# First layer, group norm and paired-head attention of an eight-core transformer stack: biases off TensorE, no zero products before x1, and products of one shape put side by side

## What was changed

It touches everything up to the output projection of layer 1, and nothing behind it.

- Layer 0: the one-row bias matmuls and the zero products are gone; z0 and v0 come from one matmul of 160 columns per half, and VectorE adds the biases, which now arrive broadcast in `in_b` (160 more columns of 128 rows), while it moves them out of PSUM. The transposes of the query features go ahead of the key-value product.
- Zero products before q and k: 4+4+2+2 before x1 are gone; 6 and 6 after the transposes of w0 and after the group sum become 5 and 7.
- Group norm: `gst`, `x1c` and `xn` are written by scalar_tensor_tensor instead of tensor_tensor or tensor_scalar.
- Attention: q and k stacks lie in two PSUM banks of their own, two pairs at a time, and the stacks of pairs 2 and 3 are made after the first maxima and scores. The order goes by pair of heads: four max_scores/scores products, two subtractions, then the values of one pair with all four column groups of 32 in turn. The maxima have three PSUM banks instead of four, the transposed scores four instead of three.
- The bias of the values is added to the attention output at its copy, the bias of the projection to x1 (`x1p`, a new ScalarE pass); the one-row matmuls for both are gone. The late heads are ordered by half of the tokens, and the fold products for a later layer all follow the projection.

```diff
-        Z0_BANK, V0_BANK, KV_BANK, SPQT_BANK, W0_BANK, W0T_BANK, GN_BANK = 0, 1, 2, 3, (4, 5), 6, 7
-        QK_BANK, STACK_BANK, V_BANK = (1, 0), (2, 3, 4, 5), 6
-        S1_BANK, ST1_BANK = (0, 1, 2, 3), (4, 5, 6)
-        U1_BANK, UT_BANK, LATE_BANK, AT_BANK, TOK_BANK = 7, 4, 2, (3, 6), (0, 1)
-        M_BANK = (4, 5, 2)
+        ZV_BANK, KV_BANK, SPQT_BANK, W0_BANK, W0T_BANK, GN_BANK = (0, 1), 2, 3, (4, 5), 6, 7
+        QK_BANK, STACK_BANK, V_BANK = (1, 0), (2, 3), 7
+        S1_BANK, ST1_BANK = (0, 1, 6), (4, 5, 2, 3)
+        U1_BANK, UT_BANK, LATE_BANK, AT_BANK, TOK_BANK = 7, 6, (0, 1), (4, 5), (2, 3)
+        M_BANK = (4, 5, 7)
...
-            keep_clock(4, GN_BANK)
-            pe.wait_ge(loaded["row"], 16)
-            pe.matmul(PS[:, Z0_BANK, 0:NCH * 2 * M0], ones[0:1, :],
-                      row[:, R_Z0:R_Z0 + 2 * M0].unsqueeze(1).to_broadcast([1, NCH, 2 * M0]), start=True, stop=False)
-            pe.matmul(PS[:, V0_BANK, 0:NCH * C], ones[0:1, :],
-                      row[:, R_V0:R_V0 + C].unsqueeze(1).to_broadcast([1, NCH, C]), start=True, stop=False)
             pe.wait_ge(loaded["a"], 16)
             for c in range(NCH):
-                i = pe.matmul(PS[:, Z0_BANK, 2 * M0 * c:2 * M0 * c + 2 * M0], x_in[:, P * c:P * c + P], in_a[:, A_Z:A_Z + 2 * M0],
-                              start=False, stop=(c == NCH - 1))
-            i.then_inc(z0_ready, 1)
-            for c in range(NCH):
-                i = pe.matmul(PS[:, V0_BANK, C * c:C * c + C], x_in[:, P * c:P * c + P], in_a[:, A_V:A_V + C],
-                              start=False, stop=(c == NCH - 1))
-            i.then_inc(v0_ready, 1)
-            keep_clock(4, GN_BANK)
-
+                i = pe.matmul(PS[:, ZV_BANK[c], 0:2 * M0 + C], x_in[:, P * c:P * c + P], in_a[:, A_Z:A_Z + 2 * M0 + C],
+                              start=True, stop=True)
+            i.then_inc(zv_ready, 1)
+
+            pe.wait_ge(loaded["b"], 16)
+            pe.wait_ge(sp_done, 1)
+            for c in range(NCH):
+                i = pe.transpose(PS[0:M0, SPQT_BANK, P * c:P * c + P], sp_t[:, c, M0:2 * M0], ident)
+            i.then_inc(spqt_ready, 1)
             pe.wait_ge(consts_ready, 2)
             pe.wait_ge(v0_done, 1)
-            pe.wait_ge(sp_done, 1)
             for c in range(NCH):
                 i = pe.matmul(PS[0:M0, KV_BANK, 0:C + 1], sp_t[:, c, 0:M0], v0[:, c, :], start=False, stop=(c == NCH - 1))
             i.then_inc(kv_ready, 1)
-            pe.wait_ge(loaded["b"], 16)
-            for c in range(NCH):
-                i = pe.transpose(PS[0:M0, SPQT_BANK, P * c:P * c + P], sp_t[:, c, M0:2 * M0], ident)
-            i.then_inc(spqt_ready, 1)
-            keep_clock(2, GN_BANK)
             pe.wait_ge(kvs_done, 1)
             pe.wait_ge(spq_done, 1)
             for c in range(NCH):
                 pe.matmul(PS[:, W0_BANK[c], 0:C + 1], spq[:, P * c:P * c + P], kvs[:, :], start=True, stop=True).then_inc(w0_ready, 1)
-            keep_clock(2, GN_BANK)
             pe.wait_ge(w0_done, 2)
             for c in range(NCH):
                 i = pe.transpose(PS[:, W0T_BANK, P * c:P * c + P], w0_tok[:, c, :], ident)
             i.then_inc(w0t_ready, 1)
-            keep_clock(6, W0_BANK[0])
+            keep_clock(5, W0_BANK[0])
             pe.wait_ge(gst_done, 1)
             pe.matmul(PS[:, GN_BANK, 0:G4 * NSTAT], gmat, gst[:, :, :].rearrange("p j s -> p (j s)"), start=True, stop=True).then_inc(gstat_ready, 1)
-
-
-            pe.wait_ge(x1_done, 1)
-            pe.matmul(PS[:, V_BANK, 0:NCH * C], ones[0:1, :], row[:, R_BV1:R_BV1 + C].unsqueeze(1).to_broadcast([1, NCH, C]),
-                      start=True, stop=False)
-            keep_clock(6, W0_BANK[0])
+            keep_clock(7, W0_BANK[0])
...
-                side = part // 2
-                return pe.matmul(PS[:, STACK_BANK[p], T * side:T * side + T],
+                return pe.matmul(PS[:, STACK_BANK[part // 2], T * (p % 2):T * (p % 2) + T],
...
-                if h >= 4:
-                    pe.wait_ge(max1_done, h - 3)
-                elif h == 1:
-
-                    pe.wait_ge(klo_done, 1)
+                if h >= 3:
+                    pe.wait_ge(max1_done, h - 2)
                 p, at = h // 2, stack_rows(h)
-                if h == 2:
-                    pe.wait_ge(stack_dve, 1)
-                elif h % 2 == 0:
-                    pe.wait_ge(stack_act, max(p, 1))
-                for c in range(NCH):
-                    m = pe.matmul(PS[:, S1_BANK[h % 4], T * c:T * c + T], stack[at, p, 0, P * c:P * c + P], stack[at, p, 1, :],
+                pe.wait_ge(stack_act, p + 1)
+                pe.wait_ge(stack_dve, p + 1)
+                for c in range(NCH):
+                    m = pe.matmul(PS[:, S1_BANK[h % 3], T * c:T * c + T], stack[at, p, 0, P * c:P * c + P], stack[at, p, 1, :],
                                   start=True, stop=True)
                 m.then_inc(s1_ready, 1)
...
-            def values(h):
-
-                pe.wait_ge(exp1_done, h + 1)
-                p, i = h // 2, h % 2
+            def values(p):
+
+                if p == 0:
+                    pe.wait_ge(v1_done, 1)
+                pe.wait_ge(exp1_done, 2 * p + 2)
                 for k in range(NCH):
-                    for c in range(NCH):
-                        j = 2 * i + c
-                        m = pe.matmul(PS[VW * j:VW * j + VW, U1_BANK, P * p:P * p + P], v_s[:, k, h, :], p1[:, h % 4, k, P * c:P * c + P],
-                                      start=(k == 0), stop=(k == NCH - 1))
+                    for i in range(2):
+                        for c in range(NCH):
+                            j = 2 * i + c
+                            m = pe.matmul(PS[VW * j:VW * j + VW, U1_BANK, P * p:P * p + P], v_s[:, k, 2 * p + i, :],
+                                          p1[:, (2 * p + i) % 4, k, P * c:P * c + P], start=(k == 0), stop=(k == NCH - 1))
                 m.then_inc(pv1_ready, 1)
...
-            def residual():
-                for c in range(NCH):
-                    pe.matmul(tok_place(c), ones[0:1, :], row[:, R_BP:R_BP + C], start=True, stop=False)
-                    pe.matmul(tok_place(c), x1[:, P * c:P * c + P], ident, start=False, stop=False)
...
             for p in range(2):
-                pick_part(Q_HI, p, q1_hi, True, False)
+                pick_part(Q_HI, p, q1_hi, p == 0, False)
             pe.wait_ge(khi_done, 1)
             for p in range(2):
-                pick_part(K_HI, p, k1_hi, False, False)
+                pick_part(K_HI, p, k1_hi, p == 0, False)
             pe.wait_ge(qlo_done, 1)
             for p in range(2):
-                pick_part(Q_LO, p, q1_lo, False, False)
+                i = pick_part(Q_LO, p, q1_lo, False, p == 1)
+            i.then_inc(stack_ready, 1)
             pe.wait_ge(klo_done, 1)
             for p in range(2):
-                pick_part(K_LO, p, k1_lo, False, True).then_inc(stack_ready, 1)
-            for p in range(2, PAIRS):
-                pick_part(Q_HI, p, q1_hi, True, False)
-                pick_part(K_HI, p, k1_hi, False, False)
-                pick_part(Q_LO, p, q1_lo, False, False)
-                pick_part(K_LO, p, k1_lo, False, True).then_inc(stack_ready, 1)
+                i = pick_part(K_LO, p, k1_lo, False, p == 1)
+            i.then_inc(stack_ready, 1)
+
             max_scores(0)
             max_scores(1)
-            max_scores(2)
-            max_scores(3)
-            for c in range(NCH):
-                i = pe.matmul(PS[:, V_BANK, C * c:C * c + C], xn[:, P * c:P * c + P], wqkv1[:, 2 * C:3 * C], start=False, stop=(c == 1))
-            i.then_inc(pv_ready, 1)
             scores(0)
             scores(1)
-            for h in range(H1):
-                subtract_max(h)
-                if h + 4 < H1:
-                    max_scores(h + 4)
-                if h == 0:
-                    scores(2)
-                else:
-                    if h <= LAST:
-                        values(h - 1)
-                    if h + 2 < H1:
-                        scores(h + 2)
-                if h == 5:
-                    residual()
-            pe.wait_ge(max1_done, 7)
-            values_late(LAST)
-            to_tokens()
+            max_scores(2)
+            pe.wait_ge(stack_act, 2)
+            for p in range(2, PAIRS):
+                pick_part(Q_HI, p, q1_hi, p == 2, False)
+                i = pick_part(Q_LO, p, q1_lo, False, p == PAIRS - 1)
+            i.then_inc(stack_ready, 1)
+            pe.wait_ge(stack_dve, 2)
+            for p in range(2, PAIRS):
+                pick_part(K_HI, p, k1_hi, p == 2, False)
+                i = pick_part(K_LO, p, k1_lo, False, p == PAIRS - 1)
+            i.then_inc(stack_ready, 1)
+            subtract_max(0)
+            for c in range(NCH):
+                i = pe.matmul(PS[:, V_BANK, C * c:C * c + C], xn[:, P * c:P * c + P], wqkv1[:, 2 * C:3 * C], start=(c == 0), stop=(c == 1))
+            i.then_inc(pv_ready, 1)
```

(180 more changed lines are left out.)

16 lines of the change are left out of this document (8 added, 8 removed).

## The program it belongs to

```python
# layer 0: linear attention (softplus features), residual
Q = einsum('bcn,mc->bmn', xf, wq) + bq ;  K = ... wk, bk ;  V = ... wv + bv
gate = (max_n(xf) + mean_n(xf));  V = gate * V
Qf, Kf = softplus(Q)^T, softplus(K)
KV = einsum('bmn,bcn->bmc', Kf, V)
norm = 1 / einsum('bnm,bm->bn', Qf, sum(Kf) + EPS)
x1 = x + gamma * einsum('bnm,bmc,bn->bcn', Qf, KV, norm)
# layer 1: group norm (32 groups), 8-head attention of 16 channels a head, residual
xn = group_norm(x1) * gn_gamma + gn_beta
q, k, v = split(w_qkv @ xn + b_qkv)                  # per head 16 x 256
attn = softmax(q^T k / 4);  a = attn @ v
x = x1 + w_proj @ a + b_proj
# then, untouched by the change: layer norm + single-head attention, layer norm + 8 experts
# (top 2), layer norm + 8-head attention, layer norm + wavelet feed-forward
```

## The kernel as it stood

| what | before |
|---|---|
| median of 2 runs | 107.25 us (106.92 to 107.59) |
| profiled execution, its own time | 105.95 us |
| its span on the slowest core | 103.9 us (102.2 to 103.9 over the cores) |
| PE, DVE, ACT, POOL busy | 93%, 58%, 46%, 23% of the span |
| zero products (line 380), all stages | 112 instructions, 18.3 us |
| x in place on the core | 3.48 us |
| x1 written (line 1030) | ends 13.52 us |
| xn written (line 1049) | ends 19.55 us |
| first q product of layer 1 (line 531) | starts 19.70 us |
| last product of the output projection of layer 1 (line 596) | ends 41.70 us |
| first transpose of the next layer's tokens (line 605) | starts 44.40 us in the chain |

### Its profile

How to read it: one execution, slowest core, us unless ns; L and a number is a source line. 1 busy time by engine, 2 the same in 40 slices (tenths; PEclk the granted TensorE clock), 3 DMA queues, 4 the chain that set the end, 5 groups by cost and what they waited for, 6 DMA issues and landing times.

```text
span 103.9 us, 1931 instructions; the slowest of 8 cores (102.2 to 103.9 us)
## 1 busy us (share of the span) xinstructions
PE 96.3 (93%) x702; PEld 84.3 (81%) x702; DVE 60.1 (58%) x190; ACT 47.6 (46%) x113; POOL 24.1 (23%) x51
## 2 busy tenths in 40 slices
PE   3999958999999999899999999999999999999990
PEld 2877747877666788787789999899999999898880
DVE  5403397467732025826775734477479989778921
ACT  4020201065342242475265755653488787761640
POOL 6414579899990000000000000002300000000000
PEclk9999997699999999999999999999999999999999
DMA  2999999940000000000000000000000000000001
GB/s 60 171 270 310 308 317 344 306 161 0 0 0 0 0 6 0 3 0 3 0 0 6 0 0 0 0 6 0 0 0 0 0 6 0 3 0 0 0 0 50
DMA packets 2058, 6.06 MB, mean 58 GB/s; under 512 B 241, under 2 KB 1025, under 8 KB 1794
## 3 DMA queue, kind: packets, MB, share of 16 engines
q1 hardware_dynamic: 2048, 5.95, 19.0%
q10 hardware_dynamic: 2, 0.00, 0.0%
HBM read 5.82 MB, written 0.13 MB: 57 GB/s over the span
## 4 chain that ended last, share of the span: by engine, by line
PE 87%; DVE 7%; issue 2%; ACT 1%; POOL 1%; DVEq 0%; ACTq 0%; POOLq 0%
PE PS L380 12%; PE PS L678 7%; PE PS L760 4%; PE PS L751 4%; PE PS L772 3%; PE PS L502 3%; PE PS L491 3%; PE PS L483 3%; PE PS L469 2%; PE PS L450 2%; PE PS L440 2%; PE PS L662 2%; PE PS L763 2%; PE PS L667 2%; PE PS L737 2%; PE PS L663 2%
## 5 line engine op out<-in xcount | busy, mean ns | idle before, releaser
L380 PE MATMUL PS<-zeros 128*128 128x128 f32 x112 | 18.3, 316 | 0.4 <-ACT mo L892 0.4
L380 PEld LDWEIGHTS PS<-zeros 128*128 128x128 f32 x112 | 16.6, 227 | 1.5 <-issue 1.4
L370 POOL TENSOR_TENSOR xs_hi<-xs,zeros 128x256 fp32r<-128x256 f32 x1 | 0.7, 726 | 40.7 <-DVE xs L1118 40.7
L875 ACT ACTIVATE p<-PS 128x512 f32<-128x512 f32 x8 | 4.8, 598 | 8.3 <-PE PS L491 8.3
L678 PE MATMUL PS<-w,hT 128*128 128x128 f32 x64 | 8.4, 278 | 0.0
L678 PEld LDWEIGHTS PS<-w,hT 128*128 128x128 f32 x64 | 7.7, 192 | 0.5 <-issue 0.5
L1203 DVE SCALAR_TENSOR_TENSOR tok<-PS,comb,tok 128x128 f32<-128x128 f32 x16 | 4.9, 346 | 5.3 <-PE PS L678 5.2
L939 ACT ACTIVATE hT<-PS,in_b 128x256 f32<-128x256 f32 x16 | 6.6, 472 | 3.0 <-PE PS L678 2.9
L963 ACT ACTIVATE p<-PS,mn 128x256 f32<-128x256 f32 x16 | 6.7, 476 | 1.1 <-DVE mn L1224 0.6
L1062 DVE TENSOR_REDUCE mx<-PS 128x2 fp32r<-128x512 f32 x8 | 5.2, 687 | 3.2 <-PE PS L469 3.2
L346 POOL TENSOR_TENSOR wfold<-wraw 128x1143 f32<-128x1143 f32 x3 | 6.3, 2091 | 0.0
(11 more groups left out here) (257 smaller groups left out, 226.7 us busy)
## 6 DMA issues: line engine op xcount, KB each, us to landing
w<-dram_w SPq DMA_DIRECT2D x2, 1024.0 KB, 13.5
wraw<-dram_wv SPq DMA_DIRECT2D x1, 576.0 KB, 7.2
woT<-dram_wo SPq DMA_DIRECT2D x1, 576.0 KB, 8.6
wraw<-dram_wq SPq DMA_DIRECT2D x1, 576.0 KB, 10.0
wraw<-dram_wk SPq DMA_DIRECT2D x1, 576.0 KB, 10.9
wf1raw<-dram_wf SPq DMA_DIRECT2D x1, 256.0 KB, 14.1
wf<-dram_wf SPq DMA_DIRECT2D x1, 256.0 KB, 14.2
in_a<-dram_a SPq DMA_DIRECT2D x1, 208.0 KB, 2.7
```

Source lines behind the costliest of these rows:

```text
L380: pe.matmul(PS[:, bank, 0:P], zeros[:, 0:P], zeros[:, 0:P], start=True, stop=True)
```

## Expected

The stretch to layer 1's projection (41.70 us) was taken as a chain with TensorE in it nearly throughout, its savings reaching the end. Savings 3.1 + 1.7 + 0.3 + 4.0 = 9.1 us give 98.2 us, range 96.2 to 101.2 in 8 of 10 cases.

## Timing with the edit

Change in run time: -2.9%.

After the change the kernel took 103.49 us (median of 11 runs, 103.08 to 103.83). Against the kernel before on the same chips the ratio is 0.9711, 95% interval 0.9658 to 0.9765: about 3% faster. The ratio sets fast runs against fast runs; the median of all ten runs of before, slow ones among them, was 109.31 us. The forecast was 98.2 us, 9.1 us off the 107.25 us of before; by the ratio 3.1 us of them came, about a third.

What follows compares the result with a forecast made beforehand.

Steps and rivals of the forecast that it cites:

- Layer 0: Start up to x1: one 160-column matmul pair ends near 4.6 us, x1 near 10.3 instead of 13.5; gain 3.1 us.
- the durations of the small products stay: Layer 0 after the projections: copy, softplus, transposes and small products keep their durations, putting x1 near 10.3 us.
- The group norm: From x1 to xn: rewritten instructions shorten the stretch, slow zero products cost some; net gain 1.7 us, xn near 14.8.
- an instruction of the form scalar_tensor_tensor does not wait for GpSimd: Group norm: taken from q_lo's 0.48 us beside GpSimd work; frees 1.6, 0.9 and 0.2 us.
- 1.6 + 0.9 + 0.2 less 0.8 us: Group norm: time freed by gst, x1c and the faster form, less the group sum held back by five slow zero products.
- The clock: Before q: zero products run unbroken from about 9.9 us, so 2.4 GHz at q, perhaps a little late; gain 0.3 us.
- a low clock through all of attention: q, stacks and attention stay at 1.2 GHz, doubling about 17 us of TensorE work: about 110 us; slower given 0.02.
- The attention: Layer 1 attention to projection: fewer tile-shape changes, earlier maxima, no projection bias rows, less some waiting on maxima; gain 4.0 us.
- the later second stacks: Attention: maxima start before the second stacks; gain 1.0 us.
- the bias rows: Attention: the projection's one-row bias products go; gain 0.8 us.

## Review

### Why the gain was a third of the forecast

**The main cause.** The reordered attention gained more than the change as a whole shows, and the rest of the change gave part of it back. With the attention alone in the kernel before, the ratio was 0.939; with layer 0, the group norm and the fewer zero products changed as well it is 0.971. The reason is VectorE standing locked in the group norm behind GpSimd's folds, which prepare the weights of a later layer. xn, the normalised tile that the first products of layer 1 (q) read, came no earlier than before (median 18.99 against 18.84 us), because x1c, its centred input, took 1.69 us and t, a step of one column, 1.96 us beside folds of 2.09 us. TensorE ran out of work at 16.5 us, waited 2.7 us, and then ran q, the stacks and the first heads at 1.2 GHz until 23 to 29 us. With the folds held back until xn, and nothing else touched in the changed kernel, it took 97.26 us, ratio 0.908, at full clock on all cores.

**Layer 0: 3.1 us forecast, 1.3 us came.** The step was that the projections, one product pair of 160 columns, no longer wait behind bias rows, and that the durations of the small products stay. The first half was nearly right: that product ended at 5.3 us (4.6 forecast; the input landed at 3.8 us instead of 3.5 and the product took 1.45 us). The durations did not stay. Without zero products around them, the key-value product took 0.99 us instead of 0.79, the query transposes 0.58 instead of 0.32, the product that gives w0 1.24 instead of 0.69 and its transposes 0.69 instead of 0.45: 1.25 us more in the chain. With the zero products put back x1 came at 10.8 to 11.3 us instead of 11.6 to 12.5. With the folds out of the way, putting them back took the kernel from 97.26 to 95.27 us, on another chip, and the spans of the cores from 93.9 to 95.4 us down to 92.6 to 93.5 us on seven of them.

**The group norm: 1.7 us net gain forecast, a loss of 1.4 us came.** From x1 to xn the cores took 6.9 us (median) instead of 5.4. This step failed outright. It said that an instruction of the form scalar_tensor_tensor does not wait for GpSimd, on the strength of q_lo, 0.48 us beside GpSimd work. But q_lo reads one operand from PSUM; x1c now reads x1 and a tile of zeros, both from SBUF, and t reads two SBUF columns. The kernel before with only the three rewritten instructions had a ratio of 1.006 (0.9986 to 1.0134), and its x1c took 1.65 us under a fold. gst, the masked statistics, did get short (0.18 us), because the earlier x1 let it run before the fold that starts at 13.8 us, not because of its form. What the earlier x1 then won was lost at the next fold: the folds start when their weights land, and x1c and t, each with two SBUF operands, waited for the ends of the folds in 13.8 to 18.3 us. There is a slip in the sum of this step as well: its terms, 1.6 + 0.9 + 0.2 less 0.8 us, give 1.9 us, not 1.7.

The Trainium skill states this on the page "SBUF — State Buffer", section "Who interferes with whom": "A DVE instruction with two SBUF inputs contends with a GpSimd instruction that reads SBUF". The traces here agree: 1.69 and 1.96 us with a fold, 0.48 and 0.21 us without one.

**The clock: 0.3 us gain forecast, a loss of 1.2 to 3.9 us came.** The step took the zero products to run unbroken from 9.9 us to q. They ran from 11.4 to 16.5 us, but xn was 4.2 us later than forecast, so they ended too early. The forecast named a low clock through all of attention as the way to lose, at 110 us; it came for some 4 to 10 us. From xn to the output projection took 16.6 us at full clock and 17.8 to 20.5 us with the part at half clock. With 17 products of zeros instead of 7 over the wait, seven of eight cores kept the clock and ended at 96.9 to 97.7 us instead of 98.7 to 101.4; the eighth, idle for 1.4 us before q, lost it and ended at 99.7 us, and the kernel took 102.17 us (median of four). The Trainium skill's page "TensorE: Matmul & The Clock Gate", section "What's actually happening", puts it as "the default state is throttled, and activity releases the throttle". The trace agrees behind the idle stretch: the granted clock was 0.50 from 20 us on and 1.00 again only after TensorE had worked for some microseconds, by 24 us on one core and 30 us on another.

**The attention: 4.0 us forecast, 5.4 us came at full clock.** The mechanism was right as far as it went: a product after one of its own tile shape costs about half of one after another shape (0.23 against 0.43 us a pair). The term was too small, for a pair of heads takes 1.90 us instead of 3.70, 1.8 us less and not 1.0. The forecast left out that the products of two heads overlap: four score products of two heads cost 0.23 us, as two of one head did, and the values of two heads over four column groups cost 0.57 us, as those of one head did. The other terms of this step (the later second stacks, the bias rows) were not measured one by one. In the changed kernel on its slowest core only 1.6 us of the gain are left (22.15 to 20.51 us), the clock took the rest. The page "TensorEngine Tiling (Array Packing)" of the Trainium skill, section "Key Properties", says that a change of tiling mode drains TensorE; the 0.23 us for four score products behind the maxima, against 0.43 us for two after another shape, agrees.

**The sum.** On the slowest cores the projection ended 2.16 us earlier: 0.52 us from xn, 1.64 us from the attention. That the kernel with the folds out of the way takes 97.26 us, close to the forecast 98.2 us, is partly luck: layer 0 gave 1.8 us less than forecast and the attention 1.4 us more. The step that decided the result is the assumption that scalar_tensor_tensor runs free beside GpSimd, and the loss of the clock hung on it; the unchanged durations in layer 0 are a second, smaller miss.

### What to carry to other kernels

Before shortening a chain that another engine interrupts, ask what starts on a schedule of its own: here the folds start when their weights land, so a chain that comes 1.3 us earlier only meets them at another instruction. An instruction seen running free beside GpSimd is evidence only for the same kinds of operands (PSUM or SBUF), not for its name. Zero products that hold the clock have to be counted at the fast pace and up to the real arrival of the next work; move the wait first, and then count them.

### What the runs showed of the hardware

- A VectorE instruction of one column (t, 0.21 us alone) can take 1.94 to 2.12 us when it reads two SBUF operands beside a GpSimd instruction of 2.09 us, while a tensor_scalar of one column (gy, 0.21 us; the first t, 0.15 us) beside the same fold does not wait.
- A tensor_scalar of 128x256 with one operand in SBUF waited too: x1c in its old form took 1.35 us beside a fold on seven cores of before, and 0.35 us on the one core of the kernel with only the attention changed where no fold ran beside it. On that core t, untouched by the change, met the next fold and took 1.94 us.
- The lock goes both ways: in the changed kernel GpSimd's first weight split took 0.91 us beside xn and 0.73 us elsewhere.
- How long TensorE idled ahead of q does not alone say whether a core loses its clock. With more zero products over the wait an idle 1.4 us cost one core its clock and 0.9 us did not cost it on another. With only the attention changed, 1.2 us idle in 14 to 16 us left core 0 at 1.00 and 1.7 us took core 5 to 0.63 in 16 to 18 us. But with the zero products of layer 0 put back into the changed kernel, core 1 idled for 2.4 us and stayed at 1.00 while core 0 idled for 2.3 us and fell to 0.50. A kernel timed by its slowest of eight cores pays for an idle stretch that some of them survive.
- The granted clock of the records does not show the slow stretch at the start: it reads 1.00 up to 18 us in the changed kernel, while its zero products from 11.6 us took 0.21 us an instruction (2.13 us for ten); in the kernel before they took 0.25 us at 2.2 us (2.01 us for eight) and 0.11 us from 10.6 us on (0.45 us for four). Where the two disagree, the duration of one product tells the level, not that column.
